# A graph-attention layer on one core: W's load first, slots turned singly, group 7's remainders and row-mean pieces on GpSimd, one step ahead of the branch

## Chip, cores and metric

One core of a Trainium2 chip runs the whole kernel. The metric is the time of one execution in device microseconds (us), the median of several runs; lower is better.

## What is computed

The input is x (4096 rows of 128), an adjacency matrix adj (4096 x 4096, some eight neighbours a row, the diagonal always set), a 128 x 128 weight W and two vectors a1 and a2. The reference, cut to what matters:

```python
h = jnp.maximum(_layernorm(x, axis=-1), 0.0)
Wh = h @ W
s1 = Wh @ a1
s2 = Wh @ a2
e = jax.nn.leaky_relu(s1[:, None] + s2[None, :], negative_slope=0.2)
att = jnp.where(adj > 0, e, NEG_INF)
att = jax.nn.softmax(att, axis=1)
return x + jax.nn.elu(att @ Wh)
```

## The kernel before, in words

**The identity.** exp(leaky_relu(s1 + s2)) is a product of a factor of the row and a factor of the column; which pair of factors holds depends only on the sign of s1 + s2. So the softmax is never made. For each column j the kernel stores two scaled copies of Wh[j], one for each sign, with the factor itself as a 129th column (for the denominator), and each of them as a high f16 part and an f16 remainder, in `Y`. A row's numerator and denominator are then the sum of one copy over the neighbours with a positive sum and of the other over the rest.

**Tiling.** 4096 rows are 32 slots of 128, 8 groups (G) of 4 slots (B). A *half* is one destination tile b of a group and one half of the columns (16 slots): 8 halves a group, 64 in all. A half (w, r) is made of three VectorE instructions: `code_edges` turns the int32 adjacency into bytes in `V` (line 452), `mask_b` ands it with the signs into `BT` (line 460), `mask_a` takes the xor (line 464). TensorE then does 16 slots with a matmul for V (line 1127) and one for BT (line 1131) each, 32 matmuls of 258 columns, into the banks PA, PB, TP and PR. `V` and `BT` are rings of 4 halves. ScalarE makes the signs (line 920, 32 instructions a group; a few of the first group are on VectorE, line 500), scales one sum (`scale_sums`, line 987), and VectorE adds the other to it (`add_sums`, line 638), which gives the bank back to TensorE (`sums_read`).

**The prologue** makes h, its transpose, Wh, the scaled copies and s1, group by group. The first two groups are normalised (group 0 on VectorE, line 441; group 1 on ScalarE, line 941) and turned by TensorE (`turn_h`, line 1081); from group 2 on x itself is turned (`turn_x`, lines 1090 and 1091) and the scale is put in later. ScalarE copies the turned group with a ReLU (`store_hT`, line 915); `project` (line 1111) multiplies by W, with W a1 and W a2 as two more columns; `read_s12` (lines 470, 473) takes s1 and s2 out, `factors` (line 930) takes the exponentials, `scale_rows` (line 487) multiplies, `high` (line 935) writes the f16 high part, and GpSimd subtracts it for the remainder (line 400); for group 7 VectorE does that (line 611). W a1 and W a2 are products and a reduce on VectorE (lines 543, 546), which need W and the a vectors spread by TensorE (line 1067), and ScalarE spreads them over 128 columns (line 910). `keep_busy` (line 1062) are matmuls whose result nobody reads.

**Row means.** A row without a neighbour gets the mean of Wh. It is summed by TensorE in f32 for groups 0 to 5 (`sum_rows`, line 1100, into a part of PB0) and for groups 6 and 7 on VectorE (two products, line 779; adds, lines 796 and 799), then by one matmul (line 1210).

**The order around the change.** Every engine runs its own list in order and waits on semaphores. Group 0 is written out: its halves go (0,0), (1,0), (0,1), (1,1), then tiles 2 and 3, and the third and the fourth half are summed in two quarters. Two extremes of s2 are turned (lines 1201, 1202), spread (line 1206) and compared (`choose_path`) to choose between this path and a general one by a branch on every engine (line 817 on VectorE); s1 goes through DRAM to all partitions (lines 407, 409). Groups 1 to 6 are a loop, group 7 is written out. VectorE enters the branch after coding (1,1), and the loop's body starts with the masks of (w,1).

## Time and profile before

| | before |
|---|---|
| median of 3 runs | 277.24 us (276.87 to 277.67) |
| the profiled execution | 278.07 us |
| its span, first to last instruction | 276.4 us |
| TensorE (PE) busy | 96% of the span |
| VectorE (DVE) busy | 89% |
| ScalarE (ACT) busy | 70% |
| GpSimd (POOL) busy | 16% |

All comes from one profiled execution. PE is a matmul, PEld its weight load. In a timeline a row gives the start in us from the span's first instruction, the time in us, engine, line, operation, output<-input, shapes and how many records (x) the row merges, then in brackets the idle time before it and what ended it; "issue" is a wait for nothing that the profile shows. The end of a matmul is modelled, so the starts are what tells its rate. An f32 matmul shows as two records.

### The profile page before, as it was taken

Reading aid. Unit: us, or ns where it says so; the run is one execution under the profiler, and the core shown is the slowest. Engines: PE = TensorE matmul, PEld = TensorE weight load, DVE = VectorE, ACT = ScalarE, POOL = GpSimd, SP = SyncE. Lnnn points to the kernel's source line nnn. Section 1 sums busy time; section 2 is a strip of 40 time slices with the busy share of each in tenths; the row PEclk is TensorE's granted clock in tenths of the full one; section 3 lists DMA queues with packets and bytes.
Section 4 is the critical chain, followed back from the end, with each engine's and each line's share of the span. In section 5 each row is a group of like instructions: output and inputs, shape, how many; then the busy total and the mean of one; then the engine's idle time right before and its main releaser. Section 6 shows DMA issues by size and latency. Waiting matters only on the chain.

```text
span 276.4 us, 6634 instructions
## 1 busy us (share of the span) xinstructions
PE 265.9 (96%) x2303; PEld 231.5 (84%) x2303; DVE 246.1 (89%) x501; ACT 192.5 (70%) x335; POOL 43.5 (16%) x68
## 2 busy tenths in 40 slices
PE   7999999899899999999999999999999999999991
PEld 5888988788788888888888888888888888888880
DVE  4799999999799999987999789978997899789983
ACT  2589997997999877787778777877787778001020
POOL 4389992110000100010001000100010000100000
PEclk9999999999999999999999999999999999999997
DMA  7999808089988897888788868898888878100100
GB/s 216 418 437 429 339 0 306 0 302 420 413 311 321 331 376 285 322 337 289 285 311 337 299 273 303 308 337 303 289 318 330 301 249 330 81 2 0 40 19 26
DMA packets 7527, 73.19 MB, mean 265 GB/s; under 512 B 903, under 2 KB 1557, under 8 KB 3029
## 3 DMA queue, kind: packets, MB, share of 16 engines
q1 hardware_dynamic: 6624, 69.47, 66.7%
q0 software_dynamic: 736, 3.42, 3.2%
q8 instruction: 10, 0.16, 0.2%
q10 hardware_dynamic: 148, 0.07, 0.1%
q14 instruction: 9, 0.07, 0.1%
HBM read 70.85 MB, written 2.11 MB: 264 GB/s over the span
## 4 chain that ended last, share of the span: by engine, by line
PE 81%; DVE 10%; issue 4%; DMA 2%; ACT 1%; DVEq 1%; ACTq 0%
PE PR L1131 18%; PE TP L1127 18%; PE PB L1131 18%; PE PA L1127 17%; DVE V L452 3%; DVE BT L460 2%; DMA BT<-in_W 2%; PE PB L1100 2%; PE TP L1091 2%; PE TP L1090 2%; PE PJ L1111 1%; PE PT L1111 1%; DVE V L464 1%; PE PA L1122 1%; PE PJ L1062 1%
## 5 line engine op out<-in xcount | busy, mean ns | idle before, releaser
L920 ACT ACTIVATE T_mem<-s1row,s (+1 forms) x248 | 156.2, 710 | 2.7 <-issue 2.3
L1127 PE MATMUL PA<-Y,V 128*128 128x258 f16 x512 | 115.4, 272 | 1.8 <-issue 1.0
L1131 PE MATMUL PB<-Y,BT 128*128 128x258 f16 x512 | 115.5, 273 | 0.0
L1127 PE MATMUL TP<-Y,V 128*128 128x258 f16 x512 | 113.7, 272 | 0.0
L1131 PE MATMUL PR<-Y,BT 128*128 128x258 f16 x512 | 113.6, 273 | 0.0
L452 DVE TENSOR_SCALAR V<-adj_sb 128x2048 uint8<-128x2048 int32 x64 | 78.8, 1231 | 12.9 <-PE PR L1131 8.8
L1127 PEld LDWEIGHTS PA<-Y,V 128*128 128x128 fp8e4 x512 | 50.1, 98 | 9.6 <-issue 2.3
L1127 PEld LDWEIGHTS TP<-Y,V 128*128 128x128 fp8e4 x512 | 50.1, 98 | 7.4 <-issue 0.2
L1131 PEld LDWEIGHTS PB<-Y,BT 128*128 128x128 fp8e4 x512 | 49.5, 97 | 7.5
L1131 PEld LDWEIGHTS PR<-Y,BT 128*128 128x128 fp8e4 x512 | 49.5, 97 | 7.5
L460 DVE TENSOR_TENSOR BT<-V,T_mem 128x512 int32<-128x512 int32 x62 | 42.8, 691 | 1.7 <-ACT T_mem L920 1.5
L464 DVE TENSOR_TENSOR V<-V,BT 128x512 int32<-128x512 int32 x62 | 43.2, 696 | 0.3
L418 POOL DMA_DIRECT2D out<-scratch x7 | 7.6, 1091 | 193.2 <-DVE scratch L672 193.2
L987 ACT ACTIVATE WhM<-PR,E 128x258 f32<-128x258 f32 x16 | 7.6, 472 | 24.1 <-PE PR L1131 24.0
L987 ACT ACTIVATE WhM<-PB,E 128x258 f32<-128x258 f32 x16 | 7.6, 473 | 22.4 <-PE PB L1131 22.4
L400 POOL TENSOR_TENSOR Y<-WhM,Y 128x258 f16<-128x258 f32 x28 | 21.6, 803 | 0.0
L996 ACT ACTIVATE scratch<-scratch 128x128 f32<-128x128 f32 x4 | 1.2, 310 | 15.2 <-DVE scratch L694 12.2
L374 POOL TENSOR_TENSOR rstd<-rstd,minushalf 128x4 f32<-128x4 f32 x8 | 10.1, 1268 | 0.6
L431 DVE BATCH_NORM_STATS2 stats<-x_sb 128x6 f32<-128x128 f32 x32 | 6.9, 277 | 3.6 <-DMA x_sb<-in_x 3.6
L935 ACT ACTIVATE Y<-WhM 128x1032 f16<-128x1032 f32 x8 | 8.5, 1068 | 1.7 <-DVE WhM L487 1.6
L1091 PE MATMUL TP<-negident,mv 128*128 128x128 f32 x48 | 9.3, 275 | 0.0
L1090 PE MATMUL TP<-ident,x_sb 128*128 128x128 f32 x48 | 9.3, 275 | 0.0
(131 smaller groups left out, 187.5 us busy)
## 6 DMA issues: line engine op xcount, KB each, us to landing
adj_sb<-in_adjT SPq DMA_DIRECT2D x30, 2048.0 KB, 7.8
adj_sb<-in_adjT SPq DMA_DIRECT2D x4, 1024.0 KB, 10.2
x_sb<-in_x SPq DMA_DIRECT2D x8, 256.0 KB, 4.8
out<-scratch POOLq DMA_DIRECT2D x7, 256.0 KB, 3.1
s1row<-s_rows POOLq DMA_DIRECT2D x1, 1536.0 KB, 10.7
out<-scratch SPq DMA_DIRECT2D x4, 64.0 KB, 2.2
BT<-in_W ACTq DMA_DIRECT2D x1, 64.0 KB, 4.5
BT<-in_a ACTq DMA_DIRECT2D x2, 0.5 KB
```

The lines of the kernel that those rows point to most:

```text
L374: pool.tensor_tensor(rstd[:, slots(w)], rstd[:, slots(w)], minushalf[:, slots(w)], ALU.pow).then_inc(rstd_ready, 1)
L400: pool.tensor_tensor(Y[:, g * B + b, :, C:2 * C], prod[:, g % RING, b], Y[:, g * B + b, :, 0:C], ALU.subtract).then_inc(y_ready, 1)
L452: dve.tensor_scalar(V[:, r % R, :], adj_sb[:, b, hf * HC:(hf + 1) * HC], 0.0, float(EDGE), ALU.is_gt, ALU.mult).then_inc(v_ready, 1)
L460: dve.tensor_tensor(half_words(BT, r), half_words(V, r), signs, ALU.bitwise_and).then_inc(bt_ready, 1)
L464: dve.tensor_tensor(half_words(V, r), half_words(V, r), half_words(BT, r), ALU.bitwise_xor).then_inc(at_ready, 1)
L920: act.activation(T8[:, (w + 1) % 2, s, :], s1row[:, bass.ds(w * GC, GC)], ACT.Sign, bias=s12[:, s, 1:2]).then_inc(signs_ready, count)
L935: act.activation(y_half(g, 0), prod[:, g % RING], ACT.Copy).then_inc(high_ready, 1)
L987: act.activation(partB[:, b, :], PB[b % 2][:, 0:2 * C], ACT.Copy, scale=E[:, 1, bass.ds(w * B + b, 1)]).then_inc(partB_ready, 1)
L1090: nc.tensor.matmul(TP[:, b * P:(b + 1) * P], x_sb[:, s, :], ident[:, :], start=True, stop=False)
L1091: t = nc.tensor.matmul(TP[:, b * P:(b + 1) * P], mv[:, s, 0:1].to_broadcast([P, P]), negident[:, :], start=False, stop=True)
L1127: return nc.tensor.matmul(PA[b % 2][:, 0:2 * C], fp8_slot(V, r, s % HS), Y[:, s, 0, :], start=s == 0, stop=s == S - 1)
L1131: return nc.tensor.matmul(PB[b % 2][:, 0:2 * C], fp8_slot(BT, r, s % HS), Y[:, s, 1, :], start=s == 0 and not beside, stop=s == S - 1)
```

## The change

W is loaded ahead of a1 and a2. Filler matmuls: five ahead of the a vectors' spread and none behind it, where there were four and three. TensorE turns each slot of group 0 as it is ready. ScalarE spreads W a2 ahead of the first `store_hT` and W a1 behind it, and takes `factors(0)` ahead of `store_hT(1)`. Group 7's remainders go from VectorE to GpSimd, which then cuts the inverse factors of groups 6 and 7 into two f16 pieces (three instructions on 8 columns). Their row sums are eight f16 matmuls over `Y` on TensorE, behind the fifth half, a copy of 2 x 258 to SBUF on VectorE, and two small matmuls. The reduces for the extremes go behind the masks of the third and fourth half, and the transposes of extremes from behind the quarters to behind the third half. ScalarE does 8 signs instead of 10 ahead of the first `scale_sums`, and still 10 ahead of the second, so 2 between them. VectorE does step(1,1) ahead of the branch, and the loop's body starts with (w,2) and ends with (w+1,1). No line of the diff touches the powers on GpSimd (line 374).

```diff
...
+    LATE = 2
+    MAX_F16 = 65472.0
...
+        inv16 = sb("inv16", [P, LATE * B, 2], f16)
+        rowsum = scratch[0:2, 3 * GC:3 * GC + 2 * C]
         meanS = sb("meanS", [P, C], f32)
...
         PX = PT[:, 0, :]
+        p_late = PJ[0:2, 1, 0:2 * C]
...
         mean_summed = sem("mean_summed")
-        rows_step = sem("rows_step")
+        pieces_step = sem("pieces_step")
+        late_summed = sem("late_summed")
+        rowsum_ready = sem("rowsum_ready")
         last_mean_summed = sem("last_mean_summed")
...
-        def last_rows(k):
-            return prod[:, (G - 2 + k) % RING, :, 0, 0:D]
...
                 invert_std(w)
-            for g in range(G - 1):
+            for g in range(G):
...
+            late = invf[:, G - LATE:G, :].rearrange("p g b -> p (g b)")
+            pool.wait_ge(inv_ready, G)
+            pool.tensor_scalar(late, late, 2.0 ** 14, MAX_F16, ALU.mult, ALU.min).then_inc(pieces_step, 1)
+            pool.wait_ge(pieces_step, 1)
+            pool.tensor_copy(inv16[:, :, 0], late).then_inc(pieces_step, 1)
+            pool.wait_ge(pieces_step, 2)
+            pool.tensor_tensor(inv16[:, :, 1], late, inv16[:, :, 0], ALU.subtract).then_inc(pieces_step, 1)
...
             with pool.Else():
-                pool.wait_ge(y_ready, S - B)
+                pool.wait_ge(y_ready, S)
                 pool.wait_ge(rows_loaded, 16)
...
             negate_s2(7)
+            first_signs(7, 2)
+            dve.wait_ge(dve_signs, 2 * DVE_SIGNS)
+            masks_behind_quarter(2)
+            masks_behind_quarter(3)
...
             dve.tensor_reduce(mm[:, 1:2], s12[:, :, 1], AX.X, ALU.min, negate=True).then_inc(mm_step, 1)
-            first_signs(7, 2)
-            dve.wait_ge(high_ready, G)
-            dve.wait_ge(y_ready, S - B)
-            dve.tensor_tensor(y_half(G - 1, 1), prod[:, (G - 1) % RING], y_half(G - 1, 0),
-                              ALU.subtract).then_inc(y_ready, B)
-            dve.wait_ge(dve_signs, 2 * DVE_SIGNS)
-            masks_behind_quarter(2)
-            masks_behind_quarter(3)
...
-                for r in range(1, GH):
+                for r in range(2, GH):
                     step(w, r, last)
...
                     step(w + 1, 0, False)
+                    step(w + 1, 1, False)
...
-            dve.wait_ge(y_ready, S)
-            for k in range(2):
-                dve.wait_ge(prod_ready, G - 1 + k)
-                dve.wait_ge(inv_ready, G - 1 + k)
-                dve.tensor_tensor(last_rows(k), last_rows(k), per_slot(invf[:, G - 2 + k, :], D), ALU.mult).then_inc(rows_step, 1)
             dve.wait_ge(e_ready, 1)
-            dve.wait_ge(mean_summed, G - 2)
+            dve.wait_ge(mean_summed, G - LATE)
             dve.wait_ge(half_summed, 1 + FIRST_ORDER.index((0, 1)))
...
             add_sums(0, 1)
-            dve.wait_ge(rows_step, 2)
-            dve.tensor_tensor(last_rows(0), last_rows(0), last_rows(1), ALU.add).then_inc(rows_step, 1)
-            for k, n in enumerate((2, 1)):
-                dve.wait_ge(rows_step, 3 + k)
-                dve.tensor_tensor(last_rows(0)[:, 0:n, :], last_rows(0)[:, 0:n, :], last_rows(0)[:, n:2 * n, :],
-                                  ALU.add).then_inc(rows_step, 1)
             code_edges(0, 6)
...
             choose_path()
+            dve.wait_ge(late_summed, 1)
+            dve.tensor_copy(rowsum[:, :], p_late).then_inc(rowsum_ready, 1)
             code_edges(0, 7)
...
             dve.wait_ge(mean_ready, 1)
-            dve.scalar_tensor_tensor(meanS[:, 0:D], PX[:, 0:D], 1.0 / N, meanS[:, 0:D], ALU.mult,
+            dve.scalar_tensor_tensor(meanS[:, 0:D], PX[:, 0:D], 2.0 ** -14 / N, meanS[:, 0:D], ALU.mult,
                                      ALU.add).then_inc(mean_ready, 1)
             dve.wait_ge(mean_ready, 2)
+            step(1, 1, False)
...
             with dve.Else():
-                dve.wait_ge(v_ready, GH + 2)
-                dve.wait_ge(at_ready, GH + 1)
+                dve.wait_ge(v_ready, GH + 3)
+                dve.wait_ge(at_ready, GH + 2)
                 dve.wait_ge(sums_read, 4)
...
         def _(act):
+            act.dma_start(W_sb[:, :], W[:, :]).then_inc(w_loaded, 16)
             for a, v in enumerate((a1, a2)):
                 act.dma_start(a_row[0:1, a * D:(a + 1) * D], v.unsqueeze(0)).then_inc(a_loaded, 16)
-            act.dma_start(W_sb[:, :], W[:, :]).then_inc(w_loaded, 16)
...
             act.wait_ge(wa_step, 3)
-            for a in (1, 0):
+            def spread_wa(a):
                 act.activation(warep[:, a, :], ones[:, :], ACT.Copy,
...
+            spread_wa(1)
...
                     act.wait_ge(y_ready, (g - RING + 1) * B)
+                    act.wait_ge(inv_ready, g - RING + 1)
+                if RING <= g < G - LATE + RING:
                     act.wait_ge(mean_summed, g - RING + 1)
...
             store_hT(0)
+            spread_wa(0)
             normalise(1)
+            factors(0)
             store_hT(1)
-            factors(0)
             factors(1)
...
             act.wait_ge(row_stored[1], 1)
-            signs(1, 0, 10)
+            signs(1, 0, 8)
             act.wait_ge(e_ready, 1)
             scale_sums(0, 0, True)
-            signs(1, 10, 12)
+            signs(1, 8, 10)
             scale_sums(0, 1, True)
-            signs(1, 12, 24)
+            signs(1, 10, 24)
             scale_sums(0, RT, True)
...
             pe.wait_ge(consts_set, 6)
-            keep_busy(PJ[:, 0, :], 4)
+            keep_busy(PJ[:, 0, :], 5)
             pe.wait_ge(a_loaded, 32)
             nc.tensor.matmul(PR[:, 0:2 * D], ones[0:1, :], a_row, start=True, stop=True).then_inc(a_spread, 1)
-            keep_busy(PJ[:, 0, :], 3)
             pe.wait_ge(wsq_ready, 1)
...
                     pe.wait_ge(hT_ready, w)
-                else:
-                    pe.wait_ge(h_ready, B)
                 for b in range(B):
+                    if not w:
+                        pe.wait_ge(h_ready, b + 1)
                     t = nc.tensor.transpose(TP[:, b * P:(b + 1) * P], h_sb[:, w % HR, b, :], ident[:, :])
...
+            def sum_late_rows():
+                pe.wait_ge(pieces_step, 3)
+                pe.wait_ge(y_ready, S)
+                for k in range(LATE * B):
+                    t = nc.tensor.matmul(p_late, inv16[:, k, :], Y[:, S - LATE * B + k, 0, :], start=k == 0,
+                                         stop=k == LATE * B - 1)
+                t.then_inc(late_summed, 1)
...
                                 sum_b(rr, rr - 2, s)
+                    if first and r == 2:
...
                         nc.tensor.matmul(PX[:, 0:2], ones[0:2, :], mmD[:, :], start=True, stop=True).then_inc(mm_spread, 1)
+                        sum_late_rows()
                     if first and r == R + 2:
-                        pe.wait_ge(rows_step, 5)
+                        pe.wait_ge(rowsum_ready, 1)
                         pe.wait_ge(mmB_ready, 1)
-                        nc.tensor.matmul(PX[:, 0:D], ones[:, :], last_rows(0)[:, 0, :], start=True,
-                                         stop=True).then_inc(last_mean_summed, 1)
+                        for k in range(2):
+                            t = nc.tensor.matmul(PX[:, 0:D], ones[0:2, :], rowsum[:, k * C:k * C + D], start=k == 0,
+                                                 stop=k == 1)
+                        t.then_inc(last_mean_summed, 1)
                     if not ((first or last) and r + 1 == GH):
...
```

## Rows read from the trace of the kernel before

**Rows 1.** The page: busy time, share of the span and instructions of each engine.

```profile
PE 265.9 (96%) x2303; PEld 231.5 (84%) x2303; DVE 246.1 (89%) x501; ACT 192.5 (70%) x335; POOL 43.5 (16%) x68
```

**Rows 2.** The chain that ended last: start us, us, what.

```profile
1.69 4.52 DMA BT<-in_W
...
7.39 0.85 PE PJ L1062 x4
...
10.52 0.89 PE PT L1111 x8
...
72.74 0.69 DVE V L464
```

**Rows 3.** Timeline of TensorE at the seams of group 0.

```profile
38.31 0.27 PE L1127 MATMUL PA<-Y,V 128*128 128x258 f16 x1
...
41.89 0.27 PE L1127 MATMUL TP<-Y,V 128*128 128x258 f16 x1
...
52.72 0.27 PE L1131 MATMUL PR<-Y,BT 128*128 128x258 f16 x1
54.03 0.27 PE L1127 MATMUL PA<-Y,V 128*128 128x258 f16 x1 [1.03 <-issue]
...
58.00 0.28 PE L1127 MATMUL PA<-Y,V 128*128 128x258 f16 x1
...
73.57 0.27 PE L1127 MATMUL PA<-Y,V 128*128 128x258 f16 x1 [0.80 <-DVE V L464]
```

**Rows 4.** Timeline of VectorE from 42 to 71 us.

```profile
42.87 0.84 DVE L519 TENSOR_TENSOR BT<-V,T_mem 128x256 int32<-128x256 int32 x1
...
44.09 0.42 DVE L519 TENSOR_TENSOR BT<-V,T_mem 128x256 int32<-128x256 int32 x1
...
46.72 1.23 DVE L611 TENSOR_TENSOR Y<-WhM,Y 128x1032 f16<-128x1032 f32 x1
...
52.04 1.29 DVE L779 TENSOR_TENSOR WhM<-WhM,invf 128x512 f32<-128x512 f32 x2
...
53.45 0.48 DVE L638 SCALAR_TENSOR_TENSOR WhM<-PA,E,WhM 128x258 f32<-128x258 f32 x1
...
57.45 0.68 DVE L796 TENSOR_TENSOR WhM<-WhM 128x512 f32<-128x512 f32 x1
...
70.99 0.69 DVE L460 TENSOR_TENSOR BT<-V,T_mem 128x512 int32<-128x512 int32 x1 [1.53 <-ACT T_mem L920]
```

**Rows 5.** Timelines of GpSimd and ScalarE from 25 to 62 us.

```profile
25.91 2.50 POOL L400 TENSOR_TENSOR Y<-WhM,Y 128x258 f16<-128x258 f32 x4
...
33.66 9.77 POOL L400 TENSOR_TENSOR Y<-WhM,Y 128x258 f16<-128x258 f32 x12
...
42.90 1.08 ACT L935 ACTIVATE Y<-WhM 128x1032 f16<-128x1032 f32 x1 [1.61 <-DVE WhM L487]
...
52.55 0.46 ACT L987 ACTIVATE WhM<-PB,E 128x258 f32<-128x258 f32 x1
...
62.20 5.01 ACT L920 ACTIVATE T_mem<-s1row,s 128x512 int8<-128x512 f32 x8
```

**Rows 6.** Timeline of all engines over the first 13 us.

```profile
3.53 0.50 PEld L1067 LDWEIGHTS PR<-BT,ones 1*128 1x128 f32 x2 [0.26 <-DMA BT<-in_a]
...
6.23 0.48 DVE L543 TENSOR_TENSOR BT<-BT,PR 128x128 f32<-128x128 f32 x2 [0.45 <-DMA BT<-in_W]
...
6.64 1.11 DVE L441 TENSOR_SCALAR scratch<-x_sb,mv,rstd 128x128 f32<-128x128 f32 x4
...
8.17 0.69 ACT L910 ACTIVATE warep<-ones,Wext 128x128 f32<-128x128 f32 x2 [1.63 <-DVE Wext L546]
...
9.13 0.60 ACT L915 ACTIVATE T_mem<-TP 128x512 f32<-128x512 f32 x1 [0.27 <-PE TP L1081]
...
12.01 0.60 ACT L915 ACTIVATE T_mem<-TP 128x512 f32<-128x512 f32 x1 [0.75 <-PE TP L1081]
...
12.50 0.48 ACT L930 ACTIVATE WhM<-s,shift 128x4 f32<-128x4 f32 x2
...
12.66 1.16 PE L1111 MATMUL PJ<-Wext,T_mem 128*128 128x130 f32 x8 [0.37 <-ACT T_mem L915]
```

More of the change, by code:

```diff
@@ L1132, in sum_b, with wait_for_half @@
                                         start=s == 0 and not beside, stop=s == S - 1)
+            def wait_for_half(w, r):
+                pe.wait_ge(at_ready, w * GH + r + 1)
+                b, hf = part(w, r)
+                if isinstance(w, int) and w == 0 and r < R:
+                    pe.wait_ge(y_ready, (hf + 1) * HS)
+                    for k in range(ROWS):
+                        pe.wait_ge(row_stored[k], 1)
+                    if b == 1:
+                        pe.wait_ge(hT_ready, G)
+                        pe.wait_ge(shift_ready, 1)
+                elif hf == 0:
+                    pe.wait_ge(sums_read, w * B + b)
+                pe.sem_inc(half_started, 1)
             turn_h(0)
```

13 lines of the change are left out of this document (removed).

## The prediction

> **What bounds the kernel now.** I read the page first: TensorE is busy for 96% of the span and VectorE for 89% [rows 1]. Then the timeline of TensorE over the first group, looking only at its seams [rows 3]. A half (32 matmuls) takes 41.89 - 38.31 = 3.58 us. The attention starts at 38.31, and the tenth half, (1,1), at 73.57: nine halves are 32.2 us, so 3.06 us lie between them. They split so: after the row at 52.72 the next matmul was due at 52.83 and came at 54.03 (1.20, wait A); the spread of the extremes pushes the next half to 58.00 instead of 57.61 (0.39); (1,1) stood 0.80 behind the drained array, 0.96 counted from where its matmul was due (72.61, wait B); what is left, 0.51, is two transposes (0.21) and the matmul of the last row mean (0.30). From 73.57 the other 55 halves at 3.58 end at 270.4, and a tail of 6.0 us closes the span of 276.4. So behind 73.57 there is nothing but TensorE's own work, and the change touches none of it. The time is: the start of the attention, plus what is put between its halves, plus waits A and B. Only these can move it.
>
> The chain of waits tells who is late: in the prologue it follows TensorE's operations one behind the other, later VectorE's, up to the xor that ends wait B (72.74 + 0.69 = 73.43) [rows 2]. The start at 38.31 itself is right behind TensorE's project(7), so it moves with TensorE's prologue.
>
> **The prologue (W first, slots turned singly, wa(0) and factors(0) moved).** W is issued at 1.69 and lands 4.52 later, at 6.21; the a vectors, issued 0.8 and 0.3 before it, are there at 3.53 [rows 2, 6]. Swapped, W should be there near 3.5 and the a vectors near 4.2 (issued 0.7 later at most). VectorE stood 0.45 for W ahead of the wa product at 6.23 [rows 6], which it no longer does, and the normalising of h (6.64, 1.11 long [rows 6]) starts at 6.3; I allow 0.1 for W's bytes ahead of x: h done at 7.5, not 7.75. Today TensorE turns the four slots together behind the filler matmuls that follow ssq (7.39, 0.85 [rows 2]), and ScalarE copies them at 9.13 [rows 6]. Now three slots are turned while the fourth is made: the last is turned at 7.9. ScalarE has one spread of wa ahead instead of two (8.17, 0.69 for both [rows 6]); behind the reduce, 0.26 earlier, it runs to 8.25; the copy starts there, 0.88 earlier. The s2 matmul and project(0) follow. But TensorE is then still at its lower level: 4 records took 0.85 at 7.39 and 8 records 0.89 at 10.52 [rows 2], that is 0.21 against 0.11 each, so 1.2 GHz and then 2.4 GHz. If the clock rises at the same moment, 10.3, project(0) ends at 10.9, not 11.4: of 0.88 half is left. ScalarE's normalise(1) moves by the copy's 0.88 less the spread now ahead of it, 0.5, and is no later than TensorE. factors(0), now ahead of store_hT(1), wants s12 (at 11.1) and takes 0.5 (12.50 [rows 6]), and the copy of hT(1) follows at 11.65, not 12.01; project(1) starts at 12.3 instead of 12.66 [rows 6]. From there TensorE runs without a break worth naming, so the start at 38.31 comes **0.4 us** earlier, and VectorE and ScalarE with it. Ends: 0.9, the whole gain at the copy, if the clock rises before 8.9; -0.2 if the a vectors are late (below).
>
> The Trainium skill, "DMA: Bandwidth & Descriptors", section on queues, rings and completion order, says that a transfer's semaphore increment lands only after every earlier write of the same DMA engine, across its queues. The 4.52 us of the small W behind x agree with it. By that rule the a vectors, now behind W and x, could wait as W did; that is rival 3, priced there from rows.
>
> **The remainder of group 7 from VectorE to GpSimd.** Removed: one instruction of 1.23 us at 46.72 [rows 4], some 1.14 to the next start. Added on GpSimd: four subtractions, from the moment high(7) is written (42.90 + 1.08 = 43.98 [rows 5]). They cost 2.50 / 4 = 0.62 each at best and 9.77 / 12 = 0.81 in the crowded stretch [rows 5]: done at 46.5 to 47.2. TensorE needs them for its third half at about 49.0, so this is covered by 1.8 us. What it costs is VectorE: an instruction of VectorE that meets GpSimd's subtraction is longer, 0.84 against 0.42 for the same mask line at 42.87 and 44.09 [rows 4]. Behind 44.0 stand the last quarter masks, four sign instructions and the masks behind the quarters. Bounds: none of them meets, 0; each of the four subtractions holds VectorE for its full 0.62, 2.5. I take four meetings at 0.42 = **1.6 us**, nearest to the two mask rows. So VectorE gains 1.14 and loses 1.6: 0.5 later up to here.
>
> The Trainium skill, "GPSIMD Engine Reference", section Key points, says that GpSimd shares its SBUF interfaces with VectorE and contends with instructions in a two-port mode or with two SBUF inputs. It speaks against moving the subtraction beside masks. If by that page the signs were hit as well as the masks, the loss lies at the upper end, rival 2; if the masks alone, at 3 x 0.42 = 1.3 and wait A would be 0.3 shorter than forecast.
>
> **Row sums of two groups from f16.** VectorE loses two products (52.04, 1.29 us with their overlap, 1.05 on the path), which stood between masks(0,4) and the first sums, and later a tree of three adds, the first 0.68 at 57.45 [rows 4], the others a half and a quarter as wide, about 1.3 in all. Three small GpSimd steps on 8 columns come in; even at a subtraction's 0.81 each they end by 49.7, wanted at 57. VectorE gets one copy of 2x258 from PSUM, priced as the 258-column step at 53.45, 0.48 [rows 4]. Neither it nor choose_path is followed by anybody late.
> - Wait A. It ends 0.58 after the sums start at 53.45 [rows 3, 4]. They also need ScalarE's scaled part: 52.55 + 0.46 [rows 5], now two signs (1.24) earlier, 51.8. VectorE: 53.45 - 0.20 - 0.16 (the pauses behind the products) - 1.05 + 0.5 = 52.5 for the mean, sums 52.7, TensorE 53.3. Wait A is 0.45, not 1.20: 0.75 gained. With no contention it is 0 (1.20 gained); with 2.5 of it 1.35 (0.15 lost).
> - TensorE does eight more matmuls of 258 columns, at 3.58 / 32 = 0.112: **0.90 us**, at the seam behind the fifth half, where nothing hides them: TensorE is the bound on both sides. Bound from above: 8 x 0.27 if nothing overlapped, 2.2; no neighbour in these rows is spaced so. The last mean becomes two matmuls instead of one (0.30 with the change of operands, 2 x 0.11 the second): **0.22** more. The two transposes only change their seam.
>
> **step(1,1) ahead of the branch.** VectorE stands 1.53 us at the branch just before mask (1,1) [rows 4]; this is nearly all of what makes wait B. Now that mask, the next coding and the xor go first. Its signs are the last of ScalarE's second group, ready at 62.20 + 5.01 = 67.2 today [rows 5] and 66.8 then. VectorE reaches the mask at 69.5 - 0.4 - 1.05 - 1.3 + 0.5 + 0.48 = 67.7 and needs 2.4 for mask, coding and xor: 70.1, where TensorE comes at 72.61 - 0.4 - 0.75 + 0.90 + 0.22 = 72.6. Wait B is gone: **0.96 gained**. What is late next is half (1,2), behind the branch: 70.1 + 1.5 + 2.4 = 74.0 against 72.6 + 3.58 = 76.2, covered by 2.2; with that cover gone it would cost what is over. In the loop the step only changes sides of the jump.
>
> **Sum.** 0.4 + 0.75 + 0.96 - 0.90 - 0.22 = **1.0 us** less. The profiled execution took 278.07 (span 276.4 and 1.67 around it), 0.8 over the median 277.24, so 277.1 in a like execution and, taken from the median, **276.2**. That no line of the diff computes powers of two groups at once changes nothing: the power instructions of GpSimd stay as they are.
>
> **Rivals.**
> 1. Slower: the clock. TensorE has three filler matmuls before ssq and gets one of them back at the start; while h is being made it does single transposes with gaps. If its rise from 1.2 to 2.4 GHz comes not at 10.3 but behind project(1) (today over at 13.8), project(0), the turning of h(1) and project(1) take 0.9 + 0.4 + 0.9 more, less about 0.4 of idle time that they fill: 1.8 lost, and wait A doesn't help since VectorE is as late. 276.2 + 1.8 = 278.0. It decides from a rise later than 12.5 on (beyond no gain). For it: the gaps. Against: the work from 8.9 on is as dense as today's.
> 2. Contention at its upper end: wait A stays, sum 0.4 - 0.15 + 0.96 - 1.12 = 0.1: 277.1. For it: where GpSimd meets VectorE its own subtractions grow from 0.62 to 0.81 as well [rows 5]. Against: four subtractions only.
> 3. The a vectors land as W does today, 4.5 after issue, at 6.2: the spread and the wa product end at 7.7, h at 8.8, the copy near 9.3: prologue -0.2, sum 0.4: 276.8.
> 4. Better: the clock rises by 8.9 and no contention: 0.8 + 1.2 + 0.96 - 1.12 = 1.8: 275.4.
>
> **How the numbers follow.** Forecast 0.38, rival 4 0.15, rival 2 0.17, rival 3 0.10, rival 1 0.13, the rest (code fetch, an unseen wait) 0.07. A measurement of this kernel can tell 0.3%, 0.83 us, from no change. Faster by over that: the forecast less 0.03 of it at its weak end, and rival 4: 0.50. Within: rivals 2 and 3, that 0.03 and half the rest: 0.34. Slower: rival 1 and the other half: 0.16. I give this last share all of rival 1 though its middle lies just at the bound. The range runs from 275.3 (rival 4) to 277.9 (short of rival 1): it leaves out some 0.1 above and less than 0.1 below. The forecast case with its own bounds is 275.7 to 276.8.
>
> **What would show it.** TensorE's first attention matmul at 37.9 (prologue); the record spacing of 0.11 from 10.3 on (clock; rival 1 if later); the fifth half 0.45 behind its due time (wait A; 0 or 1.35 for the ends); 1.3 us between the fifth and the sixth half; no gap ahead of (1,1); mask lines beside GpSimd's group 7 of 0.8 instead of 0.42; a vectors' landing before 5. For wait B: VectorE's mask (1,1) done by 71. The prediction is wrong as a whole if TensorE stands anywhere behind (1,1), or if the prologue isn't bound by it.

## The result, and the profile after

The change makes the kernel slower: 278.39 us (median of 22 runs, 277.74 to 279.09) against 277.24 of the kernel before (22 runs, 276.82 to 279.43), a ratio of 1.0034 [1.0022, 1.0046]. Forecast were 276.2 and a range of 275.3 to 277.9, which the result leaves at the top.

The page of the changed kernel (busy time, share of the span and instructions of each engine; [rows 1] for before). Its execution took 278.11 us and its span is 276.4 us.

```profile
PE 266.5 (96%) x2309; PEld 231.7 (84%) x2309; DVE 246.0 (89%) x496; ACT 192.6 (70%) x335; POOL 48.2 (17%) x75
```

This is also the span of the profile that stands ahead of the prediction, because that execution of the kernel before was 0.8 us over its kernel's median. A second profile of the same kernel, from experiment e1 below, took 277.06 us (span 275.4) and is the better neighbour. Most of what follows is read against it.

The timeline of all engines of the changed kernel over its first 13 us, beside [rows 6]:

```profile
3.93 0.87 DVE L445 BATCH_NORM_STATS2 stats<-x_sb 128x6 f32<-128x128 f32 x4 [3.93 <-DMA x_sb<-in_x]
...
4.71 1.22 PE L1075 MATMUL PR<-BT,ones 1*128 1x256 f32 x2 [0.74 <-DMA BT<-in_a]
...
8.40 0.60 ACT L920 ACTIVATE T_mem<-TP 128x512 f32<-128x512 f32 x1
...
9.82 1.06 PE L1127 MATMUL PT<-Wext,T_mem 128*128 128x130 f32 x8
...
11.11 0.49 ACT L937 ACTIVATE WhM<-s,shift 128x4 f32<-128x4 f32 x2 [0.30 <-DVE s L484]
...
12.21 1.16 PE L1127 MATMUL PJ<-Wext,T_mem 128*128 128x130 f32 x8 [0.37 <-ACT T_mem L920]
```

So far the times are as forecast: the copy of hT(0) at 8.40 (8.25 was said), project(0) over at 10.88 (10.9), project(1) at 12.21 (12.3). For project(0) this is partly luck: the copy was 0.15 late, and the clock was up early, with the records 0.11 apart from 9.82 on, where the forecast had it rise at 10.3. What went wrong comes behind it. The timeline of TensorE, beside [rows 3]:

```profile
39.00 0.27 PE L1143 MATMUL PA<-Y,V 128*128 128x258 f16 x1
...
49.62 0.27 PE L1147 MATMUL PR<-Y,BT 128*128 128x258 f16 x1
49.94 0.27 PE L1143 MATMUL PA<-Y,V 128*128 128x258 f16 x1
...
53.62 0.27 PE L1147 MATMUL PR<-Y,BT 128*128 128x258 f16 x1
54.06 0.27 PE L1143 MATMUL PA<-Y,V 128*128 128x258 f16 x1 [0.17 <-issue]
...
57.73 0.38 PE L1223 MATMUL PT<-mmD,ones 2*128 2x2 f32 x2
58.04 1.04 PE L1116 MATMUL PJ<-Y,inv 128*2 128x258 f16 x8
...
66.27 0.71 PE L1229 MATMUL PT<-scratch,ones 2*128 2x128 f32 x4
```

The attention starts at 39.00, where 37.9 was forecast. Half (1,1) starts at 74.07: between the nine halves of 3.58 us ahead of it lie 35.07 - 32.2 = 2.87 us, not 3.06. They are (each measured from when the half was due) 0.21 ahead of the fourth half (49.94 against 49.73 due), two transposes 0.22, 0.33 ahead of the fifth half (54.06 against 53.73), 1.37 for the extremes and the late rows (the sixth half at 59.01 against 57.64), 0.73 for the last mean (66.91 against 66.18). Nothing stands ahead of (1,1). So the seams give 0.19, where 0.59 was forecast, and the start loses 0.7 against the profile of before, 1.08 against e1.

The chain that ended last, from 16 to 39 us (start us, us, what):

```profile
18.27 0.45 DVE fr L497
...
20.05 1.58 DVE V L466
...
28.86 2.53 DVE T_mem L514 x3
...
38.00 1.16 PE PJ L1127 x8
```

VectorE's instructions stand in the chain of a stretch in which I had TensorE without a break. TensorE itself shows where it stood for them, by way of ScalarE's copies. One row is of the changed kernel (project(4)), the other of the kernel before (project(7)):

```profile
23.98 1.16 PE L1127 MATMUL PT<-Wext,T_mem 128*128 128x130 f32 x8 [0.61 <-ACT T_mem L920]
```

```profile
37.31 1.16 PE L1111 MATMUL PJ<-Wext,T_mem 128*128 128x130 f32 x8 [0.50 <-ACT T_mem L915]
```

From the matmuls of `sum_rows` to project(4) it is now 1.66 us, against 1.11 in e1, and to project(7) 2.09 against 1.56: 1.08 of the 1.12 that this way became longer. The wait ahead of project(7) was there already in the kernel before. The lengths of VectorE's instructions are the finding; the timeline of VectorE, its second part beside [rows 4]:

```profile
11.77 1.21 DVE L501 TENSOR_TENSOR WhM<-PT,WhM 128x1024 f32<-128x1024 f32 x1
...
18.19 0.52 DVE L497 TENSOR_TENSOR fr<-WhM,rstd 128x8 f32<-128x8 f32 x1
...
19.97 1.66 DVE L466 TENSOR_SCALAR V<-adj_sb 128x2048 uint8<-128x2048 int32 x1
...
24.08 1.20 DVE L466 TENSOR_SCALAR V<-adj_sb 128x2048 uint8<-128x2048 int32 x1
...
28.46 2.93 DVE L514 TENSOR_SCALAR T_mem<-s1row,stats 128x512 int8<-128x512 f32 x4
...
44.77 0.92 DVE L533 TENSOR_TENSOR BT<-V,T_mem 128x256 int32<-128x256 int32 x1
...
45.72 0.77 DVE L536 TENSOR_TENSOR V<-V,BT 128x256 int32<-128x256 int32 x1
...
46.59 2.29 DVE L514 TENSOR_SCALAR T_mem<-s1row,stats 128x512 int8<-128x512 f32 x4
...
68.56 0.69 DVE L474 TENSOR_TENSOR BT<-V,T_mem 128x512 int32<-128x512 int32 x1
...
70.91 0.68 DVE L474 TENSOR_TENSOR BT<-V,T_mem 128x512 int32<-128x512 int32 x1
```

And the timeline of GpSimd, beside [rows 5]:

```profile
19.89 3.49 POOL L405 TENSOR_TENSOR Y<-WhM,Y 128x258 f16<-128x258 f32 x4
...
28.85 3.06 POOL L405 TENSOR_TENSOR Y<-WhM,Y 128x258 f16<-128x258 f32 x4
...
44.74 3.06 POOL L405 TENSOR_TENSOR Y<-WhM,Y 128x258 f16<-128x258 f32 x4 [0.63 <-ACT Y L942]
```

One coding line took 1.66 us and the same line 1.20. Both overlap a group of GpSimd's subtractions: the first began 0.08 behind one (19.89), the second 0.52 ahead of the next group (24.60, not shown).

### The profile page after: what moved, and what is told of

Same layout as the page of the kernel before. It is cut to its first block, busy times and chain, and to the rows that moved or that the text cites. A ratio compares the mean times of both kernels' runs of the same rounds, so it can differ in the third digit from the quotient of the medians.

```text
span 276.4 us, 6645 instructions
## 1 busy us (share of the span) xinstructions
PE 266.5 (96%) x2309; PEld 231.7 (84%) x2309; DVE 246.0 (89%) x496; ACT 192.6 (70%) x335; POOL 48.2 (17%) x75
## 4 chain that ended last, share of the span: by engine, by line
PE 88%; ACT 4%; DVE 3%; issue 1%; DMA 1%; ACTq 0%; DVEq 0%
PE PA L1143 21%; PE PB L1147 21%; PE PR L1147 21%; PE TP L1143 21%; ACT T_mem L925 2%; DMA BT<-in_a 1%; DVE T_mem L514 1%; PE PJ L1127 1%; ACT WhM L937 1%; ACT Y L942 1%; ACT T_mem L920 1%; PE PT L1127 1%; PE PJ L1070 1%; DVE V L466 1%; PE PR L1075 0%
## 5 line engine op out<-in xcount | busy, mean ns | idle before, releaser
L405 POOL TENSOR_TENSOR Y<-WhM,Y 128x258 f16<-128x258 f32 x32 | 26.4, 856 | 0.6 <-ACT Y L942 0.6
L445 DVE BATCH_NORM_STATS2 stats<-x_sb 128x6 f32<-128x128 f32 x32 | 6.9, 276 | 3.9 <-DMA x_sb<-in_x 3.9
L648 DVE SCALAR_TENSOR_TENSOR WhM<-TP,E,WhM 128x258 f32<-128x258 f32 x15 | 7.2, 480 | 2.7 <-ACT WhM L995 2.7
```

The lines of the kernel that those rows point to most:

```text
L405: pool.tensor_tensor(Y[:, g * B + b, :, C:2 * C], prod[:, g % RING, b], Y[:, g * B + b, :, 0:C], ALU.subtract).then_inc(y_ready, 1)
```

## The experiments

The change has these parts: W first, with the fillers moved (W); the slots of h turned one by one (T); ScalarE's order of spread_wa(0), factors(0) and store_hT(1) (O); the last remainders on GpSimd (R); the extremes and transposes moved (M); the late rows summed from f16, with the products and the tree gone (L); ScalarE's signs divided otherwise (A); step(1,1) ahead of the branch (S). Each kernel below is the kernel before with some of them. The medians are us, the ratio is to the kernel before on the same chip.

**Is it the prologue, and is the kernel before as its profile says?** First the kernel before again.

> The kernel before, unchanged, for more of its profiled executions: its spans and granted clocks, and where the attention starts. If the profile of before that the prediction rests on was an ordinary execution, its span lies in the middle of these, 276.4 us, and the spans scatter within 0.3 us. If it was a late one (its time was 278.07 against the median 277.24), the spans here are mostly 275.2 to 276.0.

No line is changed. 277.06 us, 1.0002 [0.9991, 1.0013]. Its attention starts at 37.92, not 38.31. Of its timelines, VectorE's, then two single subtractions of GpSimd's, then TensorE's:

```profile
12.60 1.22 DVE L487 TENSOR_TENSOR WhM<-PT,WhM 128x1024 f32<-128x1024 f32 x1 [0.66 <-ACT WhM L930]
...
18.38 0.13 DVE L483 TENSOR_TENSOR fr<-WhM,rstd 128x8 f32<-128x8 f32 x1
...
19.77 1.20 DVE L452 TENSOR_SCALAR V<-adj_sb 128x2048 uint8<-128x2048 int32 x1
...
28.22 2.09 DVE L500 TENSOR_SCALAR T_mem<-s1row,stats 128x512 int8<-128x512 f32 x4
```

```profile
18.41 0.65 POOL L400 TENSOR_TENSOR Y<-WhM,Y 128x258 f16<-128x258 f32 x1
...
20.28 1.20 POOL L400 TENSOR_TENSOR Y<-WhM,Y 128x258 f16<-128x258 f32 x1
```

```profile
12.25 1.16 PE L1111 MATMUL PJ<-Wext,T_mem 128*128 128x130 f32 x8 [0.37 <-ACT T_mem L915]
```

project(1) starts at 12.25, only 0.04 behind the changed kernel's. The lead of 0.45 that the change seemed to have there [rows 6] was a late execution of the kernel before. The coding at 19.77 starts 0.5 ahead of the subtractions and takes 1.20; here the subtraction is the long one, 1.20 instead of 0.65. The changed kernel's coding starts 0.08 behind a subtraction and takes 1.66. Two single subtractions of the changed kernel:

```profile
18.03 0.65 POOL L405 TENSOR_TENSOR Y<-WhM,Y 128x258 f16<-128x258 f32 x1
...
19.89 0.66 POOL L405 TENSOR_TENSOR Y<-WhM,Y 128x258 f16<-128x258 f32 x1
```

So of two instructions that meet, the one that starts second is the longer one. fr (the factors of a group times its 1/std) at 18.19 falls into the subtraction of 18.03 and is over at 18.71, 0.03 behind it; in e1 fr at 18.38 starts 0.03 ahead of the subtraction of 18.41 and takes its 0.13. The single records of e1, the changed kernel and e7 from 15 to 44 us show the same wherever one of these VectorE instructions starts at least 0.03 behind a subtraction and 0.1 or more ahead of its end: fr ends 0.02 to 0.03 behind the end of that subtraction, a sign or a quarter mask 0.28, a full mask 0.55, a coding 1.08. So the instruction loses what was left of the subtraction, less 0.1 to 0.2 us.

> Only the prologue's part of the change: W first, slots turned singly, the new order of the spreads and factors(0) on ScalarE. In the changed kernel's profile the first Wh of group 1 is 0.5 us earlier than before and yet the attention starts at 39.00 us, not 38.31: between 16 and 38 us VectorE's instructions meet GpSimd's subtractions more often (four first signs take 2.93 us, not 2.08). Theory: the prologue's part does this by itself, so this kernel is 0.5 to 1.0 us slower than before, the attention starts near 39.0. Rival, the prediction's own sum: 0.4 us faster, start near 37.9.

```diff
+            act.dma_start(W_sb[:, :], W[:, :]).then_inc(w_loaded, 16)
...
+                    if not w:
+                        pe.wait_ge(h_ready, b + 1)
...
             store_hT(0)
+            spread_wa(0)
             normalise(1)
+            factors(0)
             store_hT(1)
-            factors(0)
```

278.55 us, 1.0046 [1.0031, 1.006]: the parts W, T and O alone lose at least as much as the whole change.

> The changed kernel with the prologue of before, all else changed. Theory (the loss is in the prologue): the attention starts near 38.3 us as before, and what follows is as in the changed kernel, where from the start of the attention to half (1,1) it took 0.2 us less than before; so within 0.3 us of before, 1 us faster than the changed kernel. Rival (the loss is in the eight more matmuls and the meeting of GpSimd with the masks): still 1 us slower than before.

The changed kernel, with the prologue of before:

```diff
-            act.dma_start(W_sb[:, :], W[:, :]).then_inc(w_loaded, 16)
...
-            spread_wa(0)
             normalise(1)
-            factors(0)
             store_hT(1)
+            factors(0)
```

277.2 us, 1.0003 [0.9994, 1.0012], start at 37.62: without its prologue the change costs nothing and brings nothing. Its seams have the gaps of the changed kernel (0.33, 0.44, 1.48 and 0.85 from matmul to matmul, of which 0.11 is the usual spacing). The loss lies in the prologue, and the later parts together are worth no more than their 0.2.

**Which part of the prologue?**

> Of the prologue's part only W first with its filler matmuls, and the slots turned singly; ScalarE's order (both spreads of wa, factors(0) behind store_hT(1)) as before. The prologue's part as a whole cost 1.3 us. Theory (the earlier prologue shifts GpSimd against VectorE, whichever edit does it): the first copy of hT is up to 0.5 us earlier, GpSimd's subtractions are shifted by less than in the whole, so between 0.4 faster and 0.5 slower. Rival (W first, whose a vectors land at 4.7, and fewer filler matmuls raise the clock later): most of the 1.3 us, with the records of project(0) at 0.21 spacing.

```diff
+            act.dma_start(W_sb[:, :], W[:, :]).then_inc(w_loaded, 16)
             for a, v in enumerate((a1, a2)):
...
-            keep_busy(PJ[:, 0, :], 3)
...
+                    if not w:
+                        pe.wait_ge(h_ready, b + 1)
```

277.97 us, 1.0024 [1.001, 1.0037].

> Of the prologue's part only ScalarE's order: the spread of W a1 behind store_hT(0), factors(0) ahead of store_hT(1). It brings Wh of group 0 and GpSimd's first subtraction forward by 0.8 us against VectorE's coding instructions, without moving TensorE much. Theory (GpSimd's phase against VectorE): this alone costs most of it, 0.7 to 1.3 us, with VectorE's second coding at 1.6 instead of 1.2 us and the four first signs at 2.9 instead of 2.1. Rival (clock or W): no change, within 0.3.

```diff
             store_hT(0)
+            spread_wa(0)
             normalise(1)
+            factors(0)
             store_hT(1)
-            factors(0)
```

278.45 us, 1.0052 [1.004, 1.0065]. ScalarE's order alone loses at least as much as the whole change. VectorE's timeline of e6:

```profile
19.96 1.67 DVE L452 TENSOR_SCALAR V<-adj_sb 128x2048 uint8<-128x2048 int32 x1
...
28.47 2.91 DVE L500 TENSOR_SCALAR T_mem<-s1row,stats 128x512 int8<-128x512 f32 x4
```

From 13.78 on VectorE's rows are those of the changed kernel to within 0.03 us.

**Is it the meetings with GpSimd?** e7 keeps all of e2 and adds two waits on GpSimd, so that two groups of subtractions don't begin until the coding, or the signs, are done. No wait is taken away.

> The prologue's part as in the run of it alone (1.3 us slower than before), and GpSimd now waits ahead of group 1's subtractions for VectorE's second coding and ahead of group 3's for VectorE's four first signs, so that these can't meet. Theory (meetings): the coding is back at 1.2 us and the signs at 1.7, so 1.2 us faster than without the gates, within 0.4 us of before. Rival (the loss is the clock's late rise or ScalarE's order): no better than 1.3 us slower, or worse, as GpSimd is later.

```diff
                 pool.wait_ge(high_ready, g + 1)
+                if g == 1:
+                    pool.wait_ge(v_ready, 2)
+                if g == 3:
+                    pool.wait_ge(dve_signs, DVE_SIGNS)
                 for b in range(B):
```

277.46 us, 1.0013 [1.0001, 1.0024], against 278.55 of e2: 1.1 us back by holding GpSimd up. GpSimd's timeline of e7, then VectorE's:

```profile
21.33 2.51 POOL L404 TENSOR_TENSOR Y<-WhM,Y 128x258 f16<-128x258 f32 x4 [1.39 <-DVE V L456]
...
30.04 2.51 POOL L404 TENSOR_TENSOR Y<-WhM,Y 128x258 f16<-128x258 f32 x4
```

```profile
19.98 1.20 DVE L456 TENSOR_SCALAR V<-adj_sb 128x2048 uint8<-128x2048 int32 x1
...
28.03 1.87 DVE L504 TENSOR_SCALAR T_mem<-s1row,stats 128x512 int8<-128x512 f32 x4
```

The coding is at 1.20 again, the signs at 1.87 instead of 2.91, and GpSimd's four subtractions take 2.51 instead of 3.49: both sides are freed.

> ScalarE's new order and the single turns with the gates, W behind the a vectors as before. The order alone was 1.45 us slower. Theory (the order is harmless but for the phase it gives GpSimd): within 0.3 us of before, up to 0.4 faster. Rival (the order itself holds ScalarE): still 0.7 slower or more.

```diff
+                    if not w:
+                        pe.wait_ge(h_ready, b + 1)
...
+            factors(0)
             store_hT(1)
...
+                if g == 1:
+                    pool.wait_ge(v_ready, 2)
+                if g == 3:
+                    pool.wait_ge(dve_signs, DVE_SIGNS)
```

277.41 us, 1.0009 [0.9999, 1.0019]: T, O and the gates. e6 stands at 278.45, so 1.0 comes back (T by itself changes nothing that can be measured, e9 below).

> The whole change with the two gates on GpSimd (group 1's subtractions behind the second coding, group 3's behind the first signs). Theory: the gates give back 0.9 us as in the prologue alone, so within 0.3 us of before instead of 1.15 slower. Rival (group 7's remainder and the masks lose what the gates give): still 0.7 slower or more.

The whole change, and the two gates:

```diff
+                if g == 1:
+                    pool.wait_ge(v_ready, 2)
+                if g == 3:
+                    pool.wait_ge(dve_signs, DVE_SIGNS)
```

277.47 us, 1.001 [0.9997, 1.0022]. The change without them is at 1.0034 [1.0022, 1.0046]. By the medians the three pairs of kernels show 0.9 to 1.1 us, by the ratios to the kernel before on the same chip 0.7 to 1.2.

All the profiles say it in one number, the time from project(1) to the first attention matmul:

| kernels | project(1) | attention starts | between |
|---|---|---|---|
| old order: before, e1, e3, e4, e8, e11 | 12.66, 12.25, 11.97, 12.56, 12.14, 11.99 | 38.31, 37.92, 37.62, 38.22, 37.80, 37.65 | 25.65 to 25.67 |
| old order with T: e9, e13 | 12.00, 12.02 | 37.66, 37.67 | 25.66, 25.65 |
| old order with W and T: e5, e10 | 13.21, 13.29 | 38.88, 38.96 | 25.67, 25.67 |
| new order: after, e2, e6 | 12.21, 12.97, 12.21 | 39.00, 39.75, 38.99 | 26.79, 26.78, 26.78 |
| new order, gates: e7, e14, e15, e16 | 12.23, 12.80, 12.44, 12.75 | 37.82, 38.40, 38.04, 38.35 | 25.59 to 25.60 |
| old order, one gate: e12 | 12.86 | 38.22 | 25.36 |

The order adds 1.12 whatever else is in the kernel, and the gates take 1.18 off. What else varies between these profiles up to the attention lies ahead of project(1).

**What does W first do?** In its kernels project(1) comes at 12.21, 12.23, 12.80, 12.97, 13.21 and 13.29, against 11.97 to 12.86 in the twelve profiles with W last: on average 12.79 against 12.32, but the two overlap.

> Only the slots turned singly as each is normalised; W, the filler matmuls and ScalarE's order as before. W lands at 6.2 and holds TensorE's ssq, so TensorE isn't free much before the fourth slot: theory: within 0.3 us of before. Rival (turning singly with gaps is what raises the clock late): 0.3 to 0.8 slower, project(0)'s records at 0.21 spacing.

```diff
-                else:
-                    pe.wait_ge(h_ready, B)
                 for b in range(B):
+                    if not w:
+                        pe.wait_ge(h_ready, b + 1)
```

276.97 us, 1.0008 [0.9989, 1.0027]: no difference that can be measured.

> W first and the slots turned singly, as in the run of the two (0.24% slower), but with the filler matmuls of before (four and three). In that run project(0)'s eight records took 1.76 us from 10.33, at the lower clock, and x and the a vectors landed at 3.96 and 4.6 instead of 3.6 and 3.5. Theory (the clock rises late because fillers are gone): with them back project(0) is at 0.11 spacing and the time within 0.3 us of before. Rival (what costs is W's bytes ahead of x and of the a vectors): still 0.5 us slower.

W and T with both old fillers, 4 and 3, in their places:

```diff
+            act.dma_start(W_sb[:, :], W[:, :]).then_inc(w_loaded, 16)
             for a, v in enumerate((a1, a2)):
...
+                    if not w:
+                        pe.wait_ge(h_ready, b + 1)
```

277.8 us, 1.0021 [1.0011, 1.0031]. The old fillers don't mend it. The timeline of all engines of e10:

```profile
7.28 0.64 PE L1070 MATMUL PB<-BT,ones 128*128 128x128 f32 x2
...
9.66 0.60 ACT L915 ACTIVATE T_mem<-TP 128x512 f32<-128x512 f32 x1 [0.86 <-PE TP L1081]
...
11.11 1.06 PE L1111 MATMUL PT<-Wext,T_mem 128*128 128x130 f32 x8
```

Here the a vectors come at 4.69, the fillers follow them, ssq waits behind these until 7.28, and the copy is made at 9.66. The 8 records of project(0) take 1.06, the full clock, but from 11.11. In e5, where the three fillers ahead of ssq are gone, the same records start at 10.33 and take 1.76, 0.22 each: TensorE was still on its lower level, 1.2 GHz. The timeline of TensorE of e5:

```profile
10.33 1.76 PE L1110 MATMUL PT<-Wext,T_mem 128*128 128x130 f32 x8
```

So either the fillers stand in front, or the clock rises later. Of the five kernels with W first and the fewer fillers three had the late rise (e2, e5 and e14 with project(0) at 1.75, 1.76 and 1.56), and the changed kernel and e7 ran at the full clock from 9.82 and 9.59. Of the twelve profiles with W last and the old fillers two had some of it, e12 and e16 with 1.23 and 1.39. The moment of the rise differs between executions, one profile of each is too few, and how much of it is the fillers' doing stays open. Whether W first costs time is open too: e5 and e10 lose where e9 does not, but their intervals overlap with e9's, and beside the new order nothing is seen (e2 at 1.0046 and e6, without W and T, at 1.0052; e7 at 1.0013 and e15, without W, at 1.0009).

**What are the later parts worth, one by one?**

> Only step(1,1) ahead of the branch. The prediction's sum: wait B (0.96 us ahead of half (1,1)) goes, so 0.9 to 1.0 us faster than before. Rival: the wait only moves to half (1,2) behind the branch, no change.

```diff
-                for r in range(1, GH):
+                for r in range(2, GH):
...
             dve.wait_ge(mean_ready, 2)
+            step(1, 1, False)
```

276.45 us, 0.9979 [0.9954, 1.0004]: some 0.6 by the medians, though the interval just reaches no difference. Wait B is gone and wait A stays (1.19). VectorE's masks of (1,1) and (1,2) start at 69.39 and 71.74 without a gap: the 1.53 at the branch [rows 4] is not moved but gone.

> Only the row sums of groups 6 and 7 from f16 on TensorE, with 8 and 2 signs ahead of the scaled sums; the remainder of group 7 stays on VectorE. Seams in the changed kernel: 0.97 us for the eight matmuls and 0.73 instead of 0.23 for the last mean, so 1.47 more on TensorE; VectorE is relieved of 1.05 and 1.3. Theory: wait A goes (1.2 gained), wait B shrinks (VectorE 1.9 earlier, TensorE 0.3 later: 0.96 gained), 1.47 paid: 0.5 to 0.7 us faster. The prediction's own prices (0.90 and 0.22) would make it 1.0 faster.

```diff
-            for k in range(2):
-                dve.wait_ge(prod_ready, G - 1 + k)
-                dve.wait_ge(inv_ready, G - 1 + k)
-                dve.tensor_tensor(last_rows(k), last_rows(k), per_slot(invf[:, G - 2 + k, :], D), ALU.mult).then_inc(rows_step, 1)
...
+                        sum_late_rows()
...
-            signs(1, 0, 10)
+            signs(1, 0, 8)
```

276.43 us, 0.9981 [0.9966, 0.9996]. TensorE's timeline of e11:

```profile
55.64 0.27 PE L1143 MATMUL PB<-Y,BT 128*128 128x258 f16 x1
...
56.15 1.04 PE L1112 MATMUL PJ<-Y,inv 128*2 128x258 f16 x8
57.12 0.28 PE L1139 MATMUL PA<-Y,V 128*128 128x258 f16 x1
```

With L and A waits A and B are both gone: only TensorE's own 1.37 and 0.73 are left at the seams. VectorE still stands 1.53 at the branch here (its mask (1,1) at 68.03, 2.96 earlier than in [rows 4]; the profile gives no releaser for it here), but nobody waits for it. The products and the tree had used up the cover.

> The kernel before with step(1,1) ahead of the branch, 8 and 2 signs ahead of the first two scaled sums, and VectorE's two products of the last rows moved behind the first sums and the turned s1: no more work on TensorE or GpSimd. Wait A (1.2 us) and wait B (0.96) should both go: group 0's seams show 0.2 and 0 instead; 1.5 to 1.9 us faster than before. Rival: VectorE is the bound over group 0, the same work later, so wait A comes back ahead of a later half: no more than step(1,1) alone, 0.6 faster.

```diff
             dve.tensor_scalar(mmD[:, :], ident[0:2, 0:2], mmT[:, :], None, ALU.mult).then_inc(mm_step, 1)
+            dve.wait_ge(y_ready, S)
+            for k in range(2):
+                dve.wait_ge(prod_ready, G - 1 + k)
+                dve.wait_ge(inv_ready, G - 1 + k)
+                dve.tensor_tensor(last_rows(k), last_rows(k), per_slot(invf[:, G - 2 + k, :], D), ALU.mult).then_inc(rows_step, 1)
```

276.06 us, 0.9963 [0.9949, 0.9978]: S and A, and the products stay on VectorE but behind the spread of the extremes. TensorE has nothing extra to do. Its timeline has VectorE's gaps instead:

```profile
55.78 0.27 PE L1132 MATMUL PB<-Y,BT 128*128 128x258 f16 x1
...
56.76 0.27 PE L1128 MATMUL PA<-Y,V 128*128 128x258 f16 x1 [0.40 <-DVE V L464]
...
61.14 0.27 PE L1128 MATMUL TP<-Y,V 128*128 128x258 f16 x1 [0.64 <-DVE V L464]
```

> The fastest so far (step(1,1) first, 8 and 2 signs, products moved: 1.1 us faster than before) with one gate: GpSimd's subtractions of group 3 wait for VectorE's four first signs. Theory (meetings): the signs go from 2.09 to 1.7 or 1.8 and VectorE, which is the bound from 28 to 72 us, gains 0.2 to 0.4; the start of the attention is 0.2 to 0.3 earlier if VectorE is behind it. Rival: GpSimd falls behind, its next twelve subtractions meet VectorE as often as before, no change.

e8, and one gate:

```diff
+                if g == 3:
+                    pool.wait_ge(dve_signs, DVE_SIGNS)
```

276.15 us, 0.996 [0.9948, 0.9972]. The gate takes the signs to 1.68 and 0.30 off the way to the start (25.36, the table), but no difference from e8 can be measured. In e12's trace a wait of 0.37 stands ahead of the fifth half (53.16), where e8 has none; what brought it is not shown.

> The parts of the change that gained or cost nothing alone: slots turned singly, rows from f16 with 8 and 2 signs, step(1,1) ahead of the branch; W, ScalarE's order and group 7's remainder as before. Wait A and B are both gone with the rows alone already (its seams show 1.37 and 0.73 and nothing else), so step(1,1) has nothing left to give. Theory (waits A and B are one pool): like the rows alone, 0.5 to 0.9 us faster than before. Rival (the two add): 1.2 us faster or more.

The changed kernel without its parts W, O, R and M, in the main:

```diff
-            for g in range(G):
+            for g in range(G - 1):
...
-            spread_wa(0)
             normalise(1)
-            factors(0)
             store_hT(1)
+            factors(0)
```

276.28 us, 0.9963 [0.995, 0.9977], start 37.67, and no wait at a seam. It is e3 without R and M, with T: 0.9 better than e3 by the medians. By the seams R and M cost 0.22 + 0.33, the two waits that e3 has and e13 doesn't.

> As the gated order, and the rows from f16, 8 and 2 signs, step(1,1) ahead of the branch. If the gains of the start and of group 0's seams add: 0.7 to 1.1 us faster than before, about the products moved (1.1). Rival: GpSimd, held back by the gates, ends its remainders late and the third half waits: 0.4 or less.

e13 with the new order and both gates:

```diff
+            spread_wa(0)
             normalise(1)
+            factors(0)
             store_hT(1)
-            factors(0)
...
+                if g == 1:
+                    pool.wait_ge(v_ready, 2)
+                if g == 3:
+                    pool.wait_ge(dve_signs, DVE_SIGNS)
```

276.82 us, 0.9986 [0.9976, 0.9995]: the new order with both gates adds nothing to e13; by the medians it is 0.5 worse, with project(1) at 12.75 in its profile.

e8, e12 and e13 beat both kernels, by the ratios by about 1.0 to 1.1 us against before and 2.0 against the change.

## Why the prediction was wrong, by its own steps

**The step that failed** is the last of the prologue: "From there TensorE runs without a break worth naming, so the start at 38.31 comes 0.4 us earlier, and VectorE and ScalarE with it." project(1) came when it was said to; the way from there to the attention became 1.12 longer. The start of the attention was not bound by TensorE alone: project(7) had stood 0.50 for ScalarE's copy in the very trace that the forecast was made from. Two more things were missing.

- factors(0) was followed on ScalarE only: "no later than TensorE". But it releases VectorE's scaling of group 0, which went from 12.60 (e1) to 11.77, and so sets VectorE and GpSimd 0.39 ahead of e1 at 13.78 while TensorE is 0.04 ahead. VectorE gives half of that back at 17.05, where it has to wait for project(2); GpSimd doesn't. Its second subtractions then start at 19.89, 0.39 earlier, and VectorE's coding at 19.97, 0.20 later. Their order is exchanged.
- A meeting of the two engines was priced for the moved remainders, and not here, where the same rows had the same twelve subtractions beside VectorE. Against e1, fr at 18.19 is 0.39 longer, the coding at 19.97 0.46, the signs at 28.46 0.84, and one fr 0.12 shorter: 1.57. Less the lead of 0.39 and 0.09 of waits this is 1.09, and the attention starts 1.08 later. That the meetings cause it is shown by the gates; that the exchange of two starts chooses which instruction is hit is read from the single records (under e1).

The Trainium skill, "GPSIMD Engine Reference", section Key points, says that GpSimd and VectorE share SBUF interfaces and contend when VectorE runs in a two-port mode or with two SBUF inputs. The rows agree as far as they go: with sources in SBUF the codings, signs, masks and fr are longer, and the Wh product with a PSUM source, L501, takes 1.21 to 1.23 in all of its places. The statistics of x (L445), whose one source is in SBUF, stay at 0.85 or 0.86 beside the subtractions too. In the prediction I used this page for the last remainders only, where it would have borne on everything between 15 and 38 us.

**The base.** "0.8 over the median" was noted and taken off at the end, but the 0.45 gain at project(1) was measured from that same late execution. The same prologue starts project(1) anywhere from 11.97 to 12.86 in seven profiles (those of the old order without T or W, e12 among them). W first and the single turns gain nothing over its middle (e1, 12.25). The 4.52 us from W's issue to its landing belonged to that late execution too: in the twelve profiles with W last, ScalarE got W between 4.36 and 6.23, and 6.23 is the one of the forecast. In e1 it was 5.05, and the wa product (5.69) did not wait for it, so the 0.45 that W first was to save was not there.

**W first.** "W should be there near 3.5 and the a vectors near 4.2": in the six profiles with W first W came at 4.02 to 4.15, the a vectors at 4.53 to 4.71, and x at 3.84 to 3.98 instead of 3.36 to 3.74, later by some 0.4 where 0.1 was allowed. e10 and e5 are at 1.0021 and 1.0024, T alone at 1.0008 [0.9989, 1.0027], so a loss by W itself is likely but not shown. Rival 3 (6.2) did not come about. The Trainium skill, "DMA: Bandwidth & Descriptors", section on queues, rings and completion order, says that a semaphore increment lands behind every earlier write of the same DMA engine. The direction agrees: what stands behind W comes later, by 1.1 for the a vectors.

**The remainder of group 7.** Taken at four meetings of 0.42, 1.6; measured 0.50 and 0.35 on two mask rows and 0.63 on the four signs (2.29 against 1.66), 1.48. Right.

**Wait A.** Forecast 0.45. There are 0.33, and 0.21 more ahead of the fourth half, which the prediction did not have (it is the one said to come at 49.0, there called the third): the cover of 1.8 was reckoned for GpSimd's subtractions, while VectorE's masks behind the quarters, later by the signs' longer 2.29, had less. Together 0.54, so 0.66 gained of the 0.75.

**Wait B.** 0.96 gained, as forecast, and (1,2), said to be covered by 2.2, needed no cover: the branch's 1.53 went and did not come back. The price set for it was wrong, though nothing hung on it.

**The late rows.** Forecast 0.90, measured 1.37 - 0.39 = 0.98. **The last mean**: forecast 0.22 more, measured 0.73 - 0.30 = 0.43; the two matmuls make four records (0.71 from first to last) and not two of 0.11.

**The sum** by these steps, against e1: 1.12 lost behind project(1), 0.04 gained ahead of it, 0.66 + 0.96 - 0.98 - 0.43 = 0.21 gained at the seams. That is 0.87 slower, against 1.15 by the medians. The remaining 0.28 is not assigned; the changed kernel's profile had an early rise of the clock, and executions with a late one could make it.

**The rivals.** None of them is what happened in the profile of the changed kernel. Rival 2 was contention, but for four subtractions behind 44 us; its price there was about right and its place was too small. Rival 1 gave a time near the result (278.0) by another cause: in the changed kernel's profile the clock is at its upper level from 9.82 on. A milder form of it is seen in e2, e5 and e14, where project(1) came at 12.97, 13.21 and 12.80; how often the changed kernel does so is open.

## What to carry to other kernels

Where two engines hold each other up, a step that is moved shifts all the later pairs of instructions against each other, and which of a pair starts second decides which one is longer. List the pairs of the whole stretch, before and after, and not only the ones that are added. If a second engine has slack, it can be made to wait for the end of the bound engine's long instruction: two such waits here gave back what an earlier start had lost. And read the place where a gain is counted in more than one execution: here a stretch of 12 us differed by 0.9 us between profiles with the same prologue.

## What the runs showed of the hardware

- A VectorE instruction that starts behind one of GpSimd's subtractions is over a fixed time behind that subtraction's end, so it is longer by most of what was left of it: 0.13 became 0.24 to 0.64, 0.69 became 1.03 to 1.11, 0.42 became 0.77 to 0.92, 1.20 became 1.66. If VectorE starts first, the subtraction is the longer one: 1.20 beside a coding instead of 0.65. fr at 22.69 in the changed kernel, 0.04 ahead of the next subtraction, took 0.13.
- The way from project(1) to the attention, 25.66 us of work on five engines, repeated to 0.02 us in ten profiles of nine kernels, while project(1) itself moved between 11.97 and 13.29 in them.
- VectorE stood 1.53 us at a branch when the mask was behind it [rows 4], and 0 when a step was queued ahead of it. In e11 it stood the same 1.53 without a releaser in the profile, so it is not a wait for ScalarE's signs alone.
